# Layers 2 and 3 of a graph network: block-diagonal 128x128 products replaced by four 64x64 quadrant products per pair of chunks

## The chip, the cores and the metric

The kernel runs on one core of a Trainium2 chip. The metric is the device time of one execution in microseconds (us); lower is better. Engines are named as in the profile: PE (TensorE, the matrix engine, with PEld for its weight loads), DVE (VectorE), ACT (ScalarE), POOL (GpSimd) and SP (SyncE, which here issues DMA transfers).

## The reference

There are 100000 nodes with 64 features each, 50000 edges with 64 features, and one graph. All is float32. Cut to what matters:

```python
h = relu(layernorm(x))
sums = segment_sum(edge_attr, src)                 # per node; counts likewise
v_e = sums / maximum(counts, 1)
comb = concat([h, v_e, global_attr[0]])            # 192 features
out = batchnorm(relu(comb @ W1 + b1), g1, bt1)     # mean and variance over all nodes
out = batchnorm(relu(out @ W2 + b2), g2, bt2)      # 64 x 64
out = batchnorm(relu(out @ W3 + b3), g3, bt3)      # 64 x 64
return x + out
```

A batch norm needs the mean and the variance over all nodes before the next layer can start, so each layer is a whole sweep over the nodes with a full stop behind it.

## The kernel before, in words

**Layout.** The activations of all nodes stay in SBUF, in one tensor `Z` of 128 partitions by 50000 columns (`HALF`). Partitions 0 to 63 hold the 64 features of one half of the nodes, partitions 64 to 127 those of the other half. Work goes by chunks of 1024 nodes: a chunk `c` is 512 columns of `Z` (`COLS`, the slice `zc(c)`), 97 of them (`FULL`) and a last one of 336 columns (`tail`), 98 in all. A chunk of x as it lies in DRAM has, in each partition, 8 nodes of 64 features; four 128x128 transposes on PE turn it into the layout of `Z`, and four turn it back at the end.

**Stages.** First the edges are summed into a table in DRAM (up to about 1035 us of the span), beside the layer norm of x. Layer 1 follows (to about 1226 us). Then layer 2, layer 3, and the last stage, which turns the result back, adds x and stores it.

**Layers 2 and 3.** For a layer, `Wb` (layer 2) or `Wa` (layer 3) is a 128x128 block-diagonal matrix: the 64x64 weights stand in its upper left and in its lower right quadrant, and the two other quadrants are zero. PE multiplies one chunk at a time by it (`product`, L1159 to L1165), into PSUM banks 0 to 3 in turn. ACT takes two banks, which are a pair of chunks, with one instruction (`relu`, L989 to L996), adds the bias and writes the pair back into `Z`. DVE then makes the batch-norm sums of each chunk (`see`, L718 to L722, into banks 6 and 7). Banks 0 and 1 serve even pairs, 2 and 3 odd pairs, so the product of a pair waits until ACT has taken the pair two before it. PE's waits are these:

```python
for c in range(4):
    product(c, c, None)
with pe.Fori(1, PAIRS // 2) as k:
    for i in range(4):
        product(4 * k + i, i, 4 * k - 2 + i if i % 2 == 0 else None)
```

There are 48 pairs (`PAIRS`), then the odd chunk 96 and the tail. When a layer's sums are complete, `fold` (L760 to L777 on DVE, with small products on PE and one square root on ACT) turns them into the scale and the bias of the next layer.

**Last stage.** For each chunk ACT applies the third batch norm (`affine`, L1011, into `work` slot 3 or 4), PE turns the chunk back by four transposes into bank 0 or 1 (`turn_back`, L1177 to L1184), DVE adds x (`finish`, L807 to L812), and SP stores the chunk (`store`, L389). x comes a second time from DRAM into three slots of `work`, by `reload_x` (L380 to L383); SP's queue alternates one store and one reload, and the reload of chunk c + 3 waits until DVE has finished chunk c. No scheduler is at work: each engine's order is the order of the code, and the engines meet at semaphores (`a_ready`, `z_ready`, `affine_ready`, `zT_ready`, `out_ready`).

Of the kernel before, what the change touches and what calls it, by code (L numbers as in the profile page):

```python
# [5 lines left out]
ALU = mybir.AluOpType  # L6
# [6 lines left out]
P = 128  # L13
D = 64
# [6 lines left out]
COLS = CH // 2  # L21
# [5 lines left out]
IN_Z = 70  # L27
# [6 lines left out]
def build_kernel(nc, x, src, edge_attr, global_attr, W1, b1, W2, b2, W3, b3, g1, bt1, g2, bt2, g3, bt3, out):  # L34
    N = x.shape[0]
    NE = edge_attr.shape[0]
    FULL = N // CH
    TP = 112
    TG = (N - FULL * CH) // TP
    NC = FULL + 1  # L40
    TCOLS = TP * TG // 2
    HALF = N // 2
    PAIRS = FULL // 2
# [15 lines left out]
    assert LAST_CLEARS >= 0 and GRAINS % 4 == 0 and AHEAD % 4 == 0  # L59
    assert AHEAD <= IN_Z // 2 and (IN_Z // 2 + AHEAD) * COLS <= IN_Z * COLS - GRAIN * ROW  # L60
    LATE = FULL - IN_Z
    assert FULL % 4 == 1 and LATE // 2 < IN_Z // 4

    table = nc.dram_tensor("edge_sums", (TROWS, ROW), F32, kind="Internal").ap()
    table_by_partition = table.rearrange("(p n r) c -> p n (r c)", p=P, r=GRAIN)
# [3 lines left out]
    with ExitStack() as ctx:  # L69
        def sb(name, shape, dt):  # L70
            return ctx.enter_context(nc.sbuf_tensor(name, shape, dt))

        def sem(name):
            return ctx.enter_context(nc.semaphore(name))

        ps = ctx.enter_context(nc.psum_tensor("ps", [P, 8, 512], F32))


        Z = sb("Z", [P, HALF], F32)
# [61 lines left out]
        def wk(i):  # L141
            return work[:, i, :]

        def nodes_of(dram, c, tail=False):
            if tail:
                return dram[FULL * CH:N, :].rearrange("(p g) c -> p (g c)", p=TP)
            return dram[bass.ds(c * CH, CH), :].rearrange("(p g) c -> p (g c)", p=P)

        def zc(c, tail=False, n=1):
            return Z[:, FULL * COLS:HALF] if tail else Z[:, bass.ds(c * COLS, n * COLS)]  # L150
# [9 lines left out]
        def v(i, n=1):  # L160
            return vec[:, i:i + n]
# [11 lines left out]
        x_again = [sem(f"x_again{i}") for i in range(3)]  # L173
# [40 lines left out]
        a_ready = [sem(f"a{i}_ready") for i in (2, 3)]  # L214
# [8 lines left out]
        zT_ready = sem("zT_ready")  # L223
        out_ready = sem("out_ready")
# [32 lines left out]
        def _(sp):  # L257
# [120 lines left out]

            def reload_x(c, s, free, tail=False):
                if free:  # L380
                    sp.wait_ge(out_ready, c - 2)
                n, k = (TP, TG) if tail else (P, NG)
                sp.dma_start(wk(s)[0:n, 0:k * D], nodes_of(x, c, tail)).then_inc(x_again[s], 16)  # L383

            def store(c, tail=False):
                sp.wait_ge(out_ready, c + 1)
                n = TP if tail else P
                k = TG if tail else NG
                sp.dma_start(nodes_of(out, c, tail), wk(FULL % 3)[0:n, 0:k * D] if tail else zc(c)  # L389
                             ).then_inc(out_stored, 16)  # L390

            for c in range(3):
                reload_x(c, c, False)
            with sp.Fori(0, (FULL - 4) // 3) as k:
                for s in range(3):
                    store(3 * k + s)
                    reload_x(3 * k + s + 3, s, True)
            for c in range(FULL - 4, NC):
                store(c, tail=(c == FULL))
                if c + 3 < NC:  # L400
                    reload_x(c + 3, c % 3, True, tail=(c + 3 == FULL))
# [95 lines left out]
        def _(dve):  # L497
# [256 lines left out]
            done = [0]  # L754
# [36 lines left out]
            for layer in (1, 2):  # L791
                ready, seen_sem = z_ready[layer - 1], z_seen[layer - 1]
# [14 lines left out]
            def finish(c, b, s, use, tail=False):  # L807
                n, w = (TP, TG * D) if tail else (P, COLS)
                dve.wait_ge(x_again[s], 16 * (use + 1))
                dve.wait_ge(zT_ready, c + 1)  # L810
                o = wk(s)[0:n, 0:w] if tail else zc(c)
                nc.vector.tensor_tensor(o, ps[0:n, b, 0:w], wk(s)[0:n, 0:w], ALU.add).then_inc(out_ready, 1)  # L812

            with dve.Fori(0, FULL // 6) as k:
                for i in range(6):
                    finish(6 * k + i, i % 2, i % 3, 2 * k + i // 3)
            for c in range(FULL // 6 * 6, NC):
                finish(c, c % 2, c % 3, c // 3, tail=(c == FULL))


# [1 line left out]
        def _(act):  # L822
# [156 lines left out]
            for layer in range(3):  # L979

                act.wait_ge(fold_dve, VAR_READY[layer])
                nc.scalar.activation(v(STD), v(VARC), ACT.Sqrt, bias=v(EPSC)).then_inc(fold_act, 1)
                if layer == 2:
                    break
                act.wait_ge(fold_dve, BIAS_READY[layer])
                bias = v(BIAS2 if layer == 0 else BIAS3)

                def relu(c, b, n=2, tail=False):
                    if tail:  # L989
                        s, d = ps[:, 2, 0:TCOLS], zc(0, True)  # L990
                    elif n == 1:
                        s, d = ps[:, 0, :], zc(c)
                    else:
                        s, d = ps[:, 2 * b:2 * b + 2, :], zc(c, n=2).rearrange("p (b n) -> p b n", b=2)
                    act.wait_ge(a_ready[layer], c + n)
                    nc.scalar.activation(d, s, ACT.Relu, bias=bias).then_inc(z_ready[layer], n)  # L996

                with act.Fori(0, PAIRS // 2) as k:
                    relu(4 * k, 0)
                    relu(4 * k + 2, 1)  # L1000
                relu(FULL - 1, 0, n=1)
                relu(FULL, 1, n=1, tail=True)
# [21 lines left out]
        def _(pe):  # L1024
# [117 lines left out]
            def fold(layer):  # L1142
                pe.wait_ge(fold_dve, MEAN_READY[layer])
                nc.tensor.matmul(ps[:, 5, 0:1], wk(4)[:, 0:P], v(MEAN), start=True, stop=True).then_inc(fold_pe, 1)
                pe.wait_ge(fold_dve, Q_READY[layer])
                nc.tensor.matmul(ps[:, 5, 1:2], wk(4)[:, 0:P], v(Q), start=True, stop=True).then_inc(fold_pe, 1)
                if layer == 2:
                    return
                pe.wait_ge(fold_dve, SHIFT_READY[layer])
                W = Wb if layer == 0 else Wa  # L1150
                if layer == 1:
                    pe.wait_ge(W3_in, 32)
                nc.tensor.matmul(ps[:, 5, 2:3], W[:, :], v(SHIFT), start=True, stop=True).then_inc(fold_pe, 1)

            fold(0)
            for layer in (1, 2):
                W = Wb if layer == 1 else Wa
                pe.wait_ge(fold_dve, WEIGHTS_READY[layer - 1])
                ready, done = a_ready[layer - 1], z_ready[layer - 1]  # L1159

                def product(c, bank, wait, tail=False):
                    w = TCOLS if tail else COLS
                    if wait is not None:
                        pe.wait_ge(done, wait)
                    nc.tensor.matmul(ps[:, bank, 0:w], W[:, :], zc(c, tail), start=True, stop=True).then_inc(ready, 1)  # L1165

                for c in range(4):
                    product(c, c, None)
                with pe.Fori(1, PAIRS // 2) as k:
                    for i in range(4):  # L1170
                        product(4 * k + i, i, 4 * k - 2 + i if i % 2 == 0 else None)
                product(FULL - 1, 0, FULL - 3)
                product(FULL, 2, FULL - 1, tail=True)
                fold(layer)


            def turn_back(c, b, free, tail=False):  # L1177
                n, q = (TP, TG) if tail else (P, NG)
                pe.wait_ge(affine_ready, c + 1)
                if free:  # L1180
                    pe.wait_ge(out_ready, c - 1)
                for j in range(q // 2):
                    ins = nc.tensor.transpose(ps[0:n, b, j * P:(j + 1) * P], wk(3 + b)[:, j * n:(j + 1) * n],  # L1183
                                              ident[:, :])  # L1184
                ins.then_inc(zT_ready, 1)

            turn_back(0, 0, False)
            turn_back(1, 1, False)
            with pe.Fori(1, PAIRS) as k:
                turn_back(2 * k, 0, True)  # L1190
                turn_back(2 * k + 1, 1, True)
            turn_back(FULL - 1, 0, True)
            turn_back(FULL, 1, True, tail=True)

# [23 lines left out]
```

## Time and profile before

| what | us |
|---|---|
| median of 3 runs (lowest to highest) | 1602.32 (1600.12 to 1603.12) |
| the profiled execution: its span, which is also its own time as the profile gives it | 1602.1 |
| PE busy on matmuls, in the span | 1079.3 (67%) |
| DVE busy | 1146.9 (72%) |
| ACT busy | 830.4 (52%) |
| layer 2, first product to last product's stretch (1234 to 1319) | 85.0 |
| layer 3 (1330 to 1415) | 85.0 |
| last stage (1425 to 1602) | 177.0 |

The shares of the whole span say little here, since the stages have different limits. The profile is read stage by stage: which engine never stops in a stretch, and what the others wait for.

### The profile page before, as it was taken

The page shows a single profiled execution, that of the slowest core. Times are in us where ns is not written, and L with a number is a line of the kernel's source. Part 1 is how long each engine was busy: PE and PEld are TensorE (multiplying, and loading weights), DVE is VectorE, ACT ScalarE, POOL GpSimd, SP SyncE. Part 2 cuts the span into 40 slices and gives each one's busy share as a digit, 9 for nine tenths or more (in the row PEclk, how much of TensorE's full clock was granted, in tenths as well). Part 3 has the DMA queues.
Part 4 walks back from the last instruction along what each step waited for, and adds up shares of the span by engine and source line. Part 5 has one row for each costly group of instructions (what it writes and reads, how often), then busy time and mean ns, then how long its engine had stood idle before and what let it go on. Part 6 is the DMA issues. An engine that isn't in the chain of part 4 may idle for free.

```text
span 1602.1 us, 25335 instructions
## 1 busy us (share of the span) xinstructions
PE 1079.3 (67%) x4573; PEld 670.2 (42%) x4621; DVE 1146.9 (72%) x3761; ACT 830.4 (52%) x1866; POOL 813.8 (51%) x640
## 2 busy tenths in 40 slices
PE   2576676666666666666666767088886998966665
PEld 1354454454444444444444544043333443433433
DVE  5788887877788778878876663089997776753333
ACT  7765565555555555556553221056664664644443
POOL 4047777777677677777767777655552000000000
PEclk9977777777777676778777665599998998975555
DMA  9964544544554455556554343277652000029988
GB/s 380 355 200 80 87 80 79 84 83 79 89 89 80 79 86 113 106 106 113 111 105 65 54 48 16 22 221 213 181 146 78 0 0 0 0 87 290 300 292 291
DMA packets 153980, 195.73 MB, mean 122 GB/s; under 512 B 79424, under 2 KB 80272, under 8 KB 153956
## 3 DMA queue, kind: packets, MB, share of 16 engines
q1 hardware_dynamic: 85668, 155.90, 32.1%
q0 software_dynamic: 63104, 13.23, 15.3%
q10 hardware_dynamic: 5184, 26.36, 4.0%
q14 instruction: 18, 0.15, 0.0%
q8 instruction: 6, 0.10, 0.0%
HBM read 123.16 MB, written 72.21 MB: 122 GB/s over the span
## 4 chain that ended last, share of the span: by engine, by line
POOL 30%; DMA 20%; issue 19%; PE 14%; DVE 9%; ACT 4%; DVEq 2%; SPq 1%; ACTq 1%; POOLq 0%
POOL edge_sums L457 27%; DMA edge_sums<-Z 13%; PE ps L1165 11%; DMA work<-in_x_dram 7%; DVE small L703 4%; POOL Z L442 2%; ACT Z L867 2%; DVE Z L812 1%; PE ps L1046 1%; SPq L389 1%; ACTq L890 1%; DVE Z L716 1%; DVE ps L722 1%; DVE Z L508 1%; DVE vec L765 1%
## 5 line engine op out<-in xcount | busy, mean ns | idle before, releaser
L457 POOL DMA_INDIRECT edge_sums<-Z x392 | 620.3, 1582 | 255.5 <-DMA edge_sums<-Z 123.2
L508 DVE TENSOR_SCALAR_CACHE_REDUCE Z<-Z 128x512 bf16<-128x512 int32 (+2 forms) x588 | 516.7, 886 | 7.5 <-PE ps L1048 7.3
L1046 PE MATMUL ps<-Z 128*66 128x512 bf16 (+2 forms) x588 | 176.7, 461 | 250.0 <-POOL Z L442 250.0
L722 DVE BATCH_NORM_STATS2 ps<-Z (+2 forms) x294 | 193.2, 689 | 50.9 <-ACT Z L996 50.9
L867 ACT ACTIVATE Z<-work,small 128x64 f32<-128x64 f32 (+1 forms) x654 | 226.3, 439 | 4.9 <-DVE small L621 4.9
L1046 PEld LDWEIGHTS ps<-Z 128*66 128x66 bf16 (+1 forms) x588 | 78.8, 149 | 335.9 <-POOL Z L442 267.4
L1059 PE MATMUL ps<-Z 128*128 128x66 f32 (+1 forms) x784 | 175.4, 311 | 16.6 <-ACT Z L845 16.2
L1039 PE MATMUL ps<-Z 128*128 128x512 bf16 (+4 forms) x540 | 153.9, 412 | 35.5 <-ACT Z L837 22.2
L1060 PE MATMUL ps<-Z 66*128 66x66 f32 (+1 forms) x784 | 175.5, 311 | 0.0
L1059 PEld LDWEIGHTS ps<-Z 128*128 128x128 f32 (+1 forms) x784 | 149.1, 229 | 41.8 <-issue 20.5
L540 DVE TENSOR_TENSOR Z<-Z 128x256 f32<-128x256 f32 (+1 forms) x98 | 41.5, 423 | 172.4 <-ACT Z L831 172.4
L852 ACT COPY Z<-ps 128x264 f32<-128x264 f32 (+1 forms) x98 | 36.8, 376 | 246.0 <-DMA edge_sums<-Z 224.9
L844 ACT COPY Z<-ps 128x512 f32<-128x512 f32 (+1 forms) x98 | 57.3, 585 | 205.2 <-PE ps L1048 205.2
L442 POOL TENSOR_TENSOR Z<-Z 128x256 bf16<-128x256 f32 (+1 forms) x98 | 125.6, 1282 | 66.9 <-ACT Z L837 66.9
L1183 PE MATMUL ps<-ident,work 128*128 128x128 f32 x391 | 106.1, 427 | 67.6 <-DVE Z L812 57.5
L996 ACT ACTIVATE Z<-ps,vec 128x1024 f32 (+1 forms) x100 | 109.1, 1093 | 70.0 <-PE ps L1165 70.0
L483 POOL TENSOR_TENSOR work<-work,small 128x512 f32<-128x512 f32 x98 | 101.9, 1040 | 84.9 <-DVE small L710 84.9
L812 DVE TENSOR_TENSOR Z<-ps,work 128x512 f32 (+1 forms) x97 | 67.0, 691 | 106.5 <-DMA work<-in_x_dram 95.6
L1060 PEld LDWEIGHTS ps<-Z 66*128 66x128 f32 (+1 forms) x784 | 142.9, 227 | 0.0
L1011 ACT ACTIVATE work<-Z,vec 128x512 f32 (+1 forms) x98 | 79.4, 812 | 91.3 <-PE ps L1183 90.4
L1069 PE MATMUL ps<-ident,Z 128*128 128x128 f32 x391 | 89.5, 373 | 46.4 <-ACT Z L867 46.4
L1121 PE MATMUL ps<-ident,work 128*128 128x128 f32 x391 | 64.6, 288 | 75.6 <-POOL work L483 75.6
(98 smaller groups left out, 1657.3 us busy)
## 6 DMA issues: line engine op xcount, KB each, us to landing
work<-in_x_dram SPq DMA_DIRECT2D x178, 256.0 KB, 3.1
edge_sums<-Z ACTq DMA_DIRECT2D x36, 715.0 KB, 10.4
work<-edge_sums SPq DMA_DIRECT2D x97, 260.0 KB, 2.7
out_dram<-Z SPq DMA_DIRECT2D x97, 256.0 KB, 3.0
Z<-in_src_dram SPq DMA_DIRECT2D x48, 512.0 KB
Z<-in_edge_attr_dram SPq DMA_DIRECT2D x48, 256.0 KB
parked<-Z SPq DMA_DIRECT2D x27, 256.0 KB, 2.1
Z<-parked SPq DMA_DIRECT2D x27, 256.0 KB, 2.7
```

Source lines behind the costliest of these rows:

```text
L442: nc.gpsimd.tensor_tensor(low_one[b][0:n, q, 0:D], rest[h][0:n, :].rearrange("p (j c) -> p j c", j=H), high_mid[b][0:n, q, D:P], ALU.subtr ...
L457: nc.gpsimd.indirect_dma_start(out=table, out_offset=bass.IndirectOffsetOnAxis(ap=target[b][0:n, j:j + 1], axis=0), in_=rows[b][0:n, j * L ...
L508: nc.vector.tensor_scalar(sel[h][0:n, j, first_col * n:H * n].rearrange("q (i p) -> q i p", p=n), cols[:, H * h + first_col:H * (h + 1), : ...
L722: nc.vector.bn_stats(ps[:, 6 + b, bass.ds(k * 6, 6)], zc(c, tail)).then_inc(seen_sem, 1)
L867: ins = nc.scalar.activation(h_tile[b][0:n, g * D:(g + 1) * D], tile[0:n, g * D:(g + 1) * D], ACT.Relu, bias=small[0:n, NSHIFT + b, g:g + ...
L996: nc.scalar.activation(d, s, ACT.Relu, bias=bias).then_inc(z_ready[layer], n)
L1039: nc.tensor.matmul(ps[:, h, q], high_mid[b][0:n, j, :], sel[h][0:n, j, q], start=(j == 0), stop=(j == last))
L1046: nc.tensor.matmul(lo[:, q], low_one[b][0:n, j, :], sel[h][0:n, j, q], start=(j == 0), stop=False)
L1059: nc.tensor.matmul(o, sums_hm[:, q], W1b_hm, start=True, stop=False)
L1060: ins = nc.tensor.matmul(o, sums_lo[0:LOW, q], W1b_lo[0:LOW, :], start=False, stop=True)
L1165: nc.tensor.matmul(ps[:, bank, 0:w], W[:, :], zc(c, tail), start=True, stop=True).then_inc(ready, 1)
L1183: ins = nc.tensor.transpose(ps[0:n, b, j * P:(j + 1) * P], wk(3 + b)[:, j * n:(j + 1) * n], ident[:, :])
```

## The change

Layers 2 and 3 no longer multiply a chunk by the block-diagonal matrix. For a pair of chunks (c, c + 1), PE issues four products with a 64x64 weight each, which use one quadrant of the array each, of 64 input partitions by 64 output partitions, over 512 columns. In what follows the quadrants are called by their input and output partitions: LL (low to low) and HH (high to high) take chunk c; LH (low to high) and HL (high to low) take chunk c + 1. LL and LH write the lower and the upper partitions of the pair's first bank, HH and HL the upper and the lower partitions of its second bank. So the halves of a pair are crossed after layer 2 and, in another way, after layer 3; batch-norm sums don't mind, as both halves hold the same features. The last stage puts the halves back: `finish_crossed` reads them from two banks where they belong. For that, chunk c of a pair can be finished only when both its chunks are turned, chunk c + 1 takes two instructions of half the size, and four banks are used in place of two. The counts on `a_ready` and `out_ready` are doubled. The PE loop over pairs is written out, without a loop. The products of chunk 96 and of the tail stay as they were.

```diff
--- before.py
+++ after.py
@@ -59,7 +59,7 @@
...
-    assert FULL % 4 == 1 and LATE // 2 < IN_Z // 4
+    assert FULL % 12 == 1 and LATE // 2 < IN_Z // 4
...
@@ -378,12 +378,12 @@
 
             def reload_x(c, s, free, tail=False):
                 if free:
-                    sp.wait_ge(out_ready, c - 2)
+                    sp.wait_ge(out_ready, 2 * (c - 2))
                 n, k = (TP, TG) if tail else (P, NG)
                 sp.dma_start(wk(s)[0:n, 0:k * D], nodes_of(x, c, tail)).then_inc(x_again[s], 16)
 
             def store(c, tail=False):
-                sp.wait_ge(out_ready, c + 1)
+                sp.wait_ge(out_ready, 2 * (c + 1))
                 n = TP if tail else P
                 k = TG if tail else NG
                 sp.dma_start(nodes_of(out, c, tail), wk(FULL % 3)[0:n, 0:k * D] if tail else zc(c)
@@ -809,12 +809,29 @@
                 dve.wait_ge(x_again[s], 16 * (use + 1))
                 dve.wait_ge(zT_ready, c + 1)
                 o = wk(s)[0:n, 0:w] if tail else zc(c)
-                nc.vector.tensor_tensor(o, ps[0:n, b, 0:w], wk(s)[0:n, 0:w], ALU.add).then_inc(out_ready, 1)
-
-            with dve.Fori(0, FULL // 6) as k:
-                for i in range(6):
-                    finish(6 * k + i, i % 2, i % 3, 2 * k + i // 3)
-            for c in range(FULL // 6 * 6, NC):
+                nc.vector.tensor_tensor(o, ps[0:n, b, 0:w], wk(s)[0:n, 0:w], ALU.add).then_inc(out_ready, 2)
+
+            def finish_crossed(c, i, s, use):
+
+                def by_half(t):
+                    return t.rearrange("p (j e f) -> p j e f", e=2, f=D)
+
+                b = i // 2 % 2 * 2
+                turned = ps[:, b:b + 2, :].rearrange("p b (j e f) -> p e j b f", e=2, f=D)
+                dve.wait_ge(x_again[s], 16 * (use + 1))
+                if i % 2 == 0:
+                    dve.wait_ge(zT_ready, c + 2)
+                    nc.vector.tensor_tensor(by_half(zc(c)), turned[:, 0], by_half(wk(s)[:, 0:COLS]),
+                                            ALU.add).then_inc(out_ready, 2)
+                    return
+                for e in range(2):
+                    nc.vector.tensor_tensor(by_half(zc(c))[:, :, e, :], turned[:, 1, :, 1 - e, :],
+                                            by_half(wk(s)[:, 0:COLS])[:, :, e, :], ALU.add).then_inc(out_ready, 1)
+
+            with dve.Fori(0, (FULL - 1) // 12) as k:
+                for i in range(12):
+                    finish_crossed(12 * k + i, i, i % 3, 4 * k + i // 3)
+            for c in range(FULL - 1, NC):
                 finish(c, c % 2, c % 3, c // 3, tail=(c == FULL))
 
 
@@ -992,7 +1009,7 @@
                         s, d = ps[:, 0, :], zc(c)
                     else:
                         s, d = ps[:, 2 * b:2 * b + 2, :], zc(c, n=2).rearrange("p (b n) -> p b n", b=2)
-                    act.wait_ge(a_ready[layer], c + n)
+                    act.wait_ge(a_ready[layer], 2 * (c + n))
                     nc.scalar.activation(d, s, ACT.Relu, bias=bias).then_inc(z_ready[layer], n)
 
                 with act.Fori(0, PAIRS // 2) as k:
@@ -1160,35 +1177,42 @@
 
                 def product(c, bank, wait, tail=False):
                     w = TCOLS if tail else COLS
+                    pe.wait_ge(done, wait)
+                    nc.tensor.matmul(ps[:, bank, 0:w], W[:, :], zc(c, tail), start=True, stop=True).then_inc(ready, 2)
+
+                def pair_product(c, bank, wait):
+
                     if wait is not None:
                         pe.wait_ge(done, wait)
-                    nc.tensor.matmul(ps[:, bank, 0:w], W[:, :], zc(c, tail), start=True, stop=True).then_inc(ready, 1)
-
-                for c in range(4):
-                    product(c, c, None)
-                with pe.Fori(1, PAIRS // 2) as k:
-                    for i in range(4):
-                        product(4 * k + i, i, 4 * k - 2 + i if i % 2 == 0 else None)
+                    lo, hi = slice(0, D), slice(D, P)
+                    for rows_of, cols_of, of, to in ((lo, lo, c, bank), (hi, hi, c, bank + 1),
+                                                     (lo, hi, c + 1, bank), (hi, lo, c + 1, bank + 1)):
+                        nc.tensor.matmul(ps[cols_of, to, :], W[rows_of, rows_of], Z[rows_of, of * COLS:(of + 1) * COLS],
+                                         start=True, stop=True).then_inc(ready, 1)
+
+                for c in range(0, FULL - 1, 4):
+                    pair_product(c, 0, c - 2 if c else None)
+                    pair_product(c + 2, 2, c if c else None)
                 product(FULL - 1, 0, FULL - 3)
                 product(FULL, 2, FULL - 1, tail=True)
                 fold(layer)
 
 
-            def turn_back(c, b, free, tail=False):
+            def turn_back(c, i, free, tail=False):
                 n, q = (TP, TG) if tail else (P, NG)
                 pe.wait_ge(affine_ready, c + 1)
                 if free:
-                    pe.wait_ge(out_ready, c - 1)
+                    pe.wait_ge(out_ready, 2 * (c - 2 - i % 2))
                 for j in range(q // 2):
-                    ins = nc.tensor.transpose(ps[0:n, b, j * P:(j + 1) * P], wk(3 + b)[:, j * n:(j + 1) * n],
+                    ins = nc.tensor.transpose(ps[0:n, i, j * P:(j + 1) * P], wk(3 + i % 2)[:, j * n:(j + 1) * n],
                                               ident[:, :])
                 ins.then_inc(zT_ready, 1)
 
-            turn_back(0, 0, False)
-            turn_back(1, 1, False)
-            with pe.Fori(1, PAIRS) as k:
-                turn_back(2 * k, 0, True)
-                turn_back(2 * k + 1, 1, True)
+            for c in range(4):
+                turn_back(c, c, False)
+            with pe.Fori(1, PAIRS // 2) as k:
+                for i in range(4):
+                    turn_back(4 * k + i, i, True)
             turn_back(FULL - 1, 0, True)
             turn_back(FULL, 1, True, tail=True)
 
```

**PE, layer 2, from its first product on.** In a row stand line, operation, output<-inputs, the output's partitions by columns, and waits. `z2_ready` is ACT's count of chunks. Before (the loop body is four products):

```order
L1165 MATMUL ps<-Z,Wb 128x512 [waits fold_dve]
L1165 MATMUL ps<-Z,Wb 128x512 x3
L1169 UNCONDITIONAL_BRANCH
L1169 ISA
L1165 ISA [waits z2_ready]
L1165 MATMUL ps<-Z,Wb 128x512
L1165 ISA
L1165 MATMUL ps<-Z,Wb 128x512
L1165 ISA [waits z2_ready]
```

And of the change:

```order
L1190 MATMUL ps<-Z,Wb 64x512 [waits fold_dve]
L1190 MATMUL ps<-Z,Wb 64x512 x7
L1190 MATMUL ps<-Z,Wb 64x512 [waits z2_ready]
L1190 MATMUL ps<-Z,Wb 64x512 x3
L1190 MATMUL ps<-Z,Wb 64x512 [waits z2_ready]
```

Two products of a pair have become four of half the output partitions; there is still one wait per pair, at its first product, and the branches are gone. PE's program has 767 rows where it had 596.

**DVE, last stage, from its first instruction on.** `x_again0` to `x_again2` count the loads of x into the three slots, `zT_ready` the chunks turned back. Before:

```order
L810 ISA [waits x_again0]
L812 ISA [waits zT_ready]
L812 TENSOR_TENSOR Z<-ps,work 128x512
L810 REGISTER_ALU [waits x_again1]
L812 ISA [waits zT_ready]
L812 TENSOR_TENSOR Z<-ps,work 128x512
```

And of the change:

```order
L823 ISA [waits x_again0]
L824 ISA [waits zT_ready]
L824 TENSOR_TENSOR Z<-ps,work 128x512
L828 ISA [waits x_again1]
L828 TENSOR_TENSOR Z<-ps,work 128x4x64
L828 ISA
L828 TENSOR_TENSOR Z<-ps,work 128x4x64
```

The second chunk of a pair has two instructions of 256 columns for one of 512, and no wait of its own for the transposes, since the first chunk's wait covers both.

## Rows read from the trace of the kernel before

**Rows 1.** Windows of four stages: layer 1, layer 2, layer 3, last stage.

```profile
core 0: us, PE busy (x) PEld busy (x) DVE busy (x) ACT busy (x) POOL busy (x), PEclk, DMA share, GB/s
1050.00:1220.00 170.00, 139.54 (x554) 63.62 (x552) 168.23 (x367) 111.54 (x186) 95.75 (x92) 1.00 0.66 182
1234.00:1319.00 85.00, 84.89 (x193) 36.86 (x194) 59.80 (x94) 52.31 (x47) 0.00 (x0) 0.97 0.00 0
1330.00:1415.00 85.00, 84.48 (x193) 36.55 (x194) 60.15 (x95) 52.33 (x47) 0.00 (x0) 0.97 0.00 0
1425.00:1602.00 177.00, 106.15 (x391) 69.48 (x391) 67.78 (x100) 79.43 (x98) 0.00 (x0) 0.51 0.87 285
```

**Rows 2.** Chain that ended last, 1223 to 1432: start us, us, what.

```profile
1234.11 84.93 PE ps L1165 x192
1319.16 1.12 ACT Z L996
...
1321.13 1.70 DVE ps L722 x3
...
1330.52 84.52 PE ps L1165 x192
```

**Rows 3.** Line L1165, the products: durations ns min/median/max.

```profile
L1165 PEld LDWEIGHTS ps<-Z,Wb x196: 185/190/337, 1234.1 to 1320.4; 128*128 128x128 f32 x196
L1165 PE MATMUL ps<-Z,Wb x196: 446/592/1220, 1234.1 to 1320.7; 128*128 x184, 128*128 128x512 f32 x10, 128*128 128x336 f32 x2
```

**Rows 4.** Timeline at layer 2's start: start us, us, engine line op.

```profile
1234.11 0.50 PEld L1165 LDWEIGHTS ps<-Z,Wb 128*128 128x128 f32 x2 [0.73 <-DVE Wb L789]
1234.11 3.78 PE L1165 MATMUL ps<-Z,Wb 128*128 128x512 f32 x4 [0.64 <-DVE Wb L789]
1235.12 0.34 PEld L1165 LDWEIGHTS ps<-Z,Wb 128*128 128x128 f32 x1 [0.52 <-issue]
1235.98 0.34 PEld L1165 LDWEIGHTS ps<-Z,Wb 128*128 128x128 f32 x1 [0.52 <-issue]
```

**Rows 5.** Timeline in the middle of layer 2.

```profile
1251.49 4.46 PE L1165 MATMUL ps<-Z,Wb 128*128 x10
1251.85 1.29 DVE L722 BATCH_NORM_STATS2 ps<-Z  x2 [0.42 <-ACT Z L996]
1251.92 0.19 PEld L1165 LDWEIGHTS ps<-Z,Wb 128*128 128x128 f32 x1
1252.21 1.11 ACT L996 ACTIVATE Z<-ps,vec 128x1024 f32 x1 [0.60 <-PE ps L1165]
1252.35 0.19 PEld L1165 LDWEIGHTS ps<-Z,Wb 128*128 128x128 f32 x1 [0.24 <-issue]
1252.78 0.19 PEld L1165 LDWEIGHTS ps<-Z,Wb 128*128 128x128 f32 x1 [0.24 <-issue]
1253.46 0.36 PEld L1165 LDWEIGHTS ps<-Z,Wb 128*128 128x128 f32 x2 [0.49 <-issue]
...
1253.93 1.11 ACT L996 ACTIVATE Z<-ps,vec 128x1024 f32 x1 [0.60 <-PE ps L1165]
...
1255.18 0.36 PEld L1165 LDWEIGHTS ps<-Z,Wb 128*128 128x128 f32 x2 [0.50 <-issue]
```

**Rows 6.** Lines of the last stage (1425 to 1602): busy us, mean ns, idle before.

```profile
L1183 PE MATMUL ps<-ident,work 128*128 128x128 f32 x391 | 106.1, 427 | 67.6 <-DVE Z L812 57.5 <-ACT work L1011 8.1
L812 DVE TENSOR_TENSOR Z<-ps,work 128x512 f32 (+1 forms) x97 | 67.0, 691 | 106.5 <-DMA work<-in_x_dram 95.6 <-PE ps L1183 10.8
```

**Rows 7.** Line L540, the DVE additions of 256 columns: durations ns min/median/max.

```profile
L540 DVE TENSOR_TENSOR Z<-Z x98: 413/421/436, 61.9 to 973.2; 128x256 f32<-128x256 f32 x96, 106x256 f32<-106x256 f32 x2
```

**Rows 8.** DVE's timeline at the last stage's start.

```profile
1427.40 0.69 DVE L812 TENSOR_TENSOR Z<-ps,work 128x512 f32 x1 [2.17 <-PE ps L1183]
1428.25 0.69 DVE L812 TENSOR_TENSOR Z<-ps,work 128x512 f32 x1 [0.16 <-PE ps L1183]
```

**Rows 9.** The page's third part: the queue that brings instructions.

```profile
q14 instruction: 18, 0.15, 0.0%
```

## The prediction

> **What bounds the kernel now.** The stage windows come first [rows 1]. In layers 2 and 3 PE is busy for 84.89 and 84.48 of 85.0 us at a granted clock of 0.97 of full speed (the 2.4 GHz level), while ACT has 52 and DVE 60 us of work. The chain says the same: 84.93 and 84.52 us of it lie on PE's products, with a tail of 1.12 us on ACT and 1.70 us on DVE behind [rows 2]. So two stretches, 170 us of 1602.1, are bound by PE. Layer 1 is DVE's (168 of 170 us), and the last stage is the DMA engines' (share 0.87): DVE idles 95.6 us there for x [rows 1, 6].
>
> Inside a layer, each product is two passes, a weight load and a matmul each: 196 of both for 98 chunks [rows 3]. In the middle, ACT takes a pair every 1253.93 - 1252.21 = 1.72 us, four passes of 0.43 us [rows 5]. At the start, at half clock, a pass takes 1235.98 - 1235.12 = 0.86 us [rows 4]. 192 passes at 0.43 are 82.6 us; the 2.3 us left of 84.9 are about six half-clock passes, one and a half pairs. So 46 pairs per layer run at 1.72 us.
>
> Two details decide the change. First, passes start one by one in program order: the weight load of the next begins with the start of the one before it (1251.92, 1252.35, 1252.78 [rows 5]). The two passes of one product stand next to each other and use the same part of the array, so the second can't stream before the first is through. Second, the ring of two bank pairs is nearly closed. A pair's last pass starts at 1251.49 and has streamed by 1251.92; ACT starts at 1252.21 (0.29 later), runs 1.11, and PE's next load for these banks starts at 1253.46, 0.14 after ACT's end [rows 5]. That is 1.54 us from the last streamed column to the load. PE's four passes of the other pair take 1.72, and cover it with 0.18 us to spare, in which the load itself must fall.
>
> **The change part by part.** *Products.* Per pair, two products of two passes become four of two passes, eight passes of 512 columns, each on a quarter of the array. If a pass may start as soon as the pass before it in the program has started and its own quadrant is free, then LL's second pass waits 0.43 us for LL's first and HH's first stands behind it and starts with it; HH's second waits for HH's first, LH's first starts with that, and so on. In units of 0.43, the starts are LL 0 and 1, HH 1 and 2, LH 2 and 3, HL 3 and 4; the next pair's LL starts at 4. At any time two quadrants of four work, and a pair takes four units, 1.72 us, as before. The doubled rate is lost to the order of the passes.
>
> What is lost besides is latency. A pair's last pass now ends at 5 units = 2.15 us, not at 4. The ring becomes 2.15 + 1.54 + the time from the load's start to the first pass. That last time no row shows for a load of 64 columns; from below it is 0, and from above 0.16: the first pass of the layer, 0.86 before the second at 1235.12, streams from about 1234.27, 0.16 after its load began at half clock and 128 columns [rows 4]. I take 0.08, as the new load has half the columns. The ring then is 3.77 us for two pairs, 1.885 per pair (bounds 1.845 to 1.925), against 1.72: +0.165 x 46 x 2 layers = **+15.2 us** (11.5 to 18.9). The half-clock pairs add nothing, since the ring is hidden there. The loads under the passes cost nothing: they take 0.19 us beside a pass of 0.43 and go to another quadrant; if that cover fails, see the fourth case.
>
> That passes start in order is shown here only for passes on the same part of the array. The Trainium skill (TensorE: Matmul & The Clock Gate, "What overlaps and what doesn't") states that matmuls start and end strictly in program order and that only weight loads are pulled ahead; by that rule the sum is the one above. It speaks against the change, and no row here tests it across quadrants.
>
> *Loop written out.* PE's program grows from 596 to 767 rows; the queue that brings instructions moved 18 packets at 0.0% [rows 9], and each matmul streams for 0.43 us, which hides the fetch. 0; without cover PE would stand idle with no releaser.
>
> *Last stage.* The second chunk of a pair costs DVE two additions of 256 columns: 0.42 each, as between SBUF tiles [rows 7], so 0.84 for 0.69, +0.15 on 48 chunks, 7 us of work. It lies under DVE's 95.6 us of waiting for x [rows 6]. Only through the three x slots can it reach the end: the reload of c + 3 waits for the finish of c, and along a slot every second chunk is a split one, so at most 0.15 per 6 chunks, 16 x 0.15 = 2.4 us, if latency alone set the rate; with the DMA engines at 0.87 I take half, 1.2. The first chunk now waits for both transposes, about 0.85 us later (DVE's first two additions start at 1427.40 and 1428.25 [rows 8]); I take 0.8. The four banks let PE turn a pair ahead, and DVE's 10.8 us behind PE [rows 6] may shrink, at best by 3. Together **+2 us** (-3 to +3.5).
>
> *The sum.* 1602.1 + 15.2 + 2.0 = 1619 us against the profiled execution; the median shown, 1602.32, is 0.2 above it. The case's own range is 1610 to 1625.
>
> **The rivals.**
> *Four quadrants at once.* If a pass waits only for its own quadrant, and those behind it go on, a pair takes two units, 0.86 us. The ring is (0.86 + 1.54 + 0.08) / 2 = 1.24 per pair, ACT needs 1.11, and DVE's 1.29 for two chunks [rows 5] ends last: 0.43 saved x 92 pairs = 39.6, less 2: **1565 us**. Eight loads of at most 0.19 are 1.52 us, and would leave 0.20 x 92 = 18: 1586. For it speaks that the quadrants share no weights, inputs or outputs; against it that two passes of one quadrant are neighbours in the program. The Trainium skill (TensorEngine Tiling (Array Packing), "Key Properties") states that tiles run weight loads and matmuls in parallel; by that alone this case is the outcome. No row here has two quadrants.
> *No net change.* Two quadrants run at a time, but so that a pair is still done after four units; then the ring stays as it is, and only the last stage counts: 1604.
> *Loads in the open.* If the load of the next quadrant starts only when the stalled pass before it starts, each of the four changes of quadrant shows it, 0.08 to 0.17: a pair takes 2.04 to 2.40, +0.32 to 0.68 x 92: 1634 to 1667.
> *No overlap at all.* If products of different quadrants don't overlap, or if PE, with half its array idle, is granted the lower clock (0.51 in the last stage, where it only transposes [rows 1]), a pair takes 3.44: +1.72 x 92 = 158: 1762.
>
> **How the numbers follow.** In-order passes 0.38, four at once 0.32, loads in the open 0.13, no net change 0.10, no overlap 0.07. The first leads because rows 5 show the order of starts that it needs; the second follows because that order is seen only where it couldn't be otherwise. The prediction is 1619. For 8 in 10 the range must take in the second case and the near part of the fourth: 1563 to 1642. A measurement of this kernel can tell about 0.2%, 3.2 us: faster 0.32, same 0.10, slower 0.58.
>
> **What would show it.** *Right:* in the middle of layer 2 a pair comes every 1.85 to 1.93 us by ACT's starts, passes start in steps of 0.43 with two sharing a start, layer 2's stretch grows from 85 to about 92.5, and PE waits for ACT once per pair. *Four at once:* ACT's starts 1.3 apart, DVE never idle, the stretch at 62 to 66. *Loads in the open:* steps of 0.5 or more at each change of quadrant, and no wait for ACT. *No overlap:* eight starts of 0.43 per pair. In the last stage DVE should still wait for x, and the stretch stay within 174 to 181. The prediction is wrong if a pair takes less than 1.72 us, or over 1.95.

## The result and the profile after

The changed kernel takes 1551.77 us (median of 4 runs, 1550.2 to 1554.26) where the kernel before took 1601.22 (4 runs, 1599.59 to 1603.12): a ratio of 0.9707, 95% interval 0.9679 to 0.9735. That is 49 us faster, where 1619 was forecast. The profiled execution took 1554.26 us, with a span of 1552.5.

The windows of layer 2, layer 3 and the last stage answer to [rows 1]. They reach from a layer's first product to the end of its last pair's products:

```profile
core 0: us, PE busy (x) PEld busy (x) DVE busy (x) ACT busy (x) POOL busy (x), PEclk, DMA share, GB/s
1229.70:1290.20 60.50, 53.48 (x384) 10.48 (x384) 56.51 (x91) 51.71 (x47) 0.00 (x0) 0.96 0.00 1
1302.30:1362.80 60.50, 52.42 (x384) 10.39 (x384) 56.28 (x91) 50.86 (x47) 0.00 (x0) 0.97 0.00 1
1373.00:1552.50 179.50, 95.35 (x391) 75.68 (x391) 71.15 (x150) 79.27 (x98) 0.00 (x0) 0.51 0.86 281
```

A layer's products take 60.5 us where they took 85, at the same granted clock, and PE no longer works without a stop. Twice as many passes are recorded, 384 per layer, each still as long as a pass of 512 columns. The line of the products answers to [rows 3] (durations in ns, min/median/max):

```profile
L1190 PEld LDWEIGHTS ps<-Z,Wb x384: 129/132/227, 1229.7 to 1289.7; 64*64 64x64 f32 x192
L1190 PE MATMUL ps<-Z,Wb x384: 589/640/1112, 1229.7 to 1290.1; 64*64 64x512 f32 x192
```

How they lie shows in the timeline of the middle of layer 2 (start us, us, engine line op), which answers to [rows 5]:

```profile
1259.32 5.08 DVE L722 BATCH_NORM_STATS2 ps<-Z  x8
1259.71 1.09 PE L1190 MATMUL ps<-Z,Wb 64*64 64x512 f32 x8
...
1259.84 2.31 ACT L1013 ACTIVATE Z<-ps,vec 128x1024 f32 x2 [0.18 <-PE ps L1190]
1261.01 0.21 PEld L1190 LDWEIGHTS ps<-Z,Wb 64*64 64x64 f32 x8 [1.08 <-ACT Z L1013]
...
1262.20 0.21 PEld L1190 LDWEIGHTS ps<-Z,Wb 64*64 64x64 f32 x8 [0.99 <-ACT Z L1013]
1262.33 2.31 ACT L1013 ACTIVATE Z<-ps,vec 128x1024 f32 x2 [0.18 <-PE ps L1190]
1263.50 0.21 PEld L1190 LDWEIGHTS ps<-Z,Wb 64*64 64x64 f32 x8 [1.09 <-ACT Z L1013]
```

All eight weight loads of a pair lie within 0.21 us, less than half a pass, and then PE's loads idle for ACT, once per pair. Two pairs come every 1263.50 - 1261.01 = 2.49 us, 1.245 per pair, where it was 1.72. Cut into short windows, line L1190 alone, the same pair shows its passes by their count (x is the number of instructions that run in the window):

```profile
core 0: us, PE busy (x) PEld busy (x), PEclk, DMA share, GB/s
1261.00:1261.04 0.04, 0.03 (x4) 0.03 (x4) 1.00 0.00 0
1261.04:1261.48 0.44, 0.44 (x4) 0.17 (x8) 1.00 0.00 0
1261.48:1261.52 0.04, 0.04 (x8) 0.00 (x0) 1.00 0.00 0
```

Four passes start within 0.04 us, then none for 0.44, then four more. In the trace the four early passes raise no semaphore and the four late ones raise `a_ready`, in all 96 pairs of the two layers; in the kernel before, it is the second pass of a product that raises it. So the first four are the first passes of LL, HH, LH and HL. In PE's program LL's second pass stands ahead of HH's first. It has been passed by all three.

The two layers are measured best by the start of DVE's `bn_aggr`, which ends a layer's sums: first and last of its three executions enclose layers 2 and 3. Before and after (one row of each kernel's line L765):

```profile
L765 DVE BATCH_NORM_AGGREGATE vec<-ps x3: 2814/2814/2814, 1226.4 to 1418.8; 128x2 f32<-128x588 f32 x3
```

```profile
L765 DVE BATCH_NORM_AGGREGATE vec<-ps x3: 2814/2814/2815, 1222.0 to 1367.2; 128x2 f32<-128x588 f32 x3
```

192.4 us became 145.2: 47.2 us gained. From the third `bn_aggr` to the end it was 1602.1 - 1418.8 = 183.3, and is 1552.5 - 1367.2 = 185.3: 2.0 lost. The spans differ by 49.6; the 4.4 us left lie ahead of layer 2's sums, in the edge stage, which no edit touches. In the profiles of this study layer 1 began anywhere between 1027 and 1042 us, so this part is put down to the execution and not to the change.

### The profile page after: what moved, and what is told of

It is laid out like the page before. It is cut to its first block, busy times and chain, and to the rows that moved or that the text cites. A ratio compares the mean times of both kernels' runs of the same rounds, so it can differ in the third digit from the quotient of the medians.

```text
span 1552.5 us, 25842 instructions
## 1 busy us (share of the span) xinstructions
PE 1011.0 (65%) x5005; PEld 625.1 (40%) x5005; DVE 1147.6 (74%) x3809; ACT 830.0 (53%) x1866; POOL 814.3 (52%) x640
## 4 chain that ended last, share of the span: by engine, by line
POOL 30%; issue 23%; DMA 20%; DVE 14%; DVEq 4%; ACT 3%; PE 3%; SPq 1%; ACTq 1%; POOLq 1%
POOL edge_sums L457 27%; DMA edge_sums<-Z 12%; DMA work<-in_x_dram 7%; DVE ps L722 4%; DVE small L703 4%; POOL Z L442 2%; ACT Z L884 2%; DVE Z L508 1%; DVEq L722 1%; SPq L389 1%; ACTq L907 1%; DVEq L793 1%; PE ps L1063 1%; DVE Z L824 1%; DVE Z L716 1%
## 5 line engine op out<-in xcount | busy, mean ns | idle before, releaser
L1063 PE MATMUL ps<-Z 128*66 128x512 bf16 (+2 forms) x588 | 173.4, 454 | 245.9 <-POOL Z L442 245.9
L722 DVE BATCH_NORM_STATS2 ps<-Z (+2 forms) x294 | 188.4, 687 | 8.3 <-ACT Z L1013 8.1
L1056 PE MATMUL ps<-Z 128*128 128x512 bf16 (+2 forms) x588 | 169.1, 419 | 29.0 <-ACT Z L854 18.8
L540 DVE TENSOR_TENSOR Z<-Z 128x256 f32<-128x256 f32 (+1 forms) x98 | 42.0, 429 | 167.9 <-ACT Z L848 167.9
L1207 PE MATMUL ps<-ident,work 128*128 128x128 f32 x391 | 95.3, 424 | 77.3 <-DVE Z L828 74.6
L973 ACT COPY Z<-ps 128x512 f32 (+1 forms) x98 | 57.4, 585 | 110.7 <-PE ps L1138 110.7
L1207 PEld LDWEIGHTS ps<-ident,work 128*128 128x128 f32 x391 | 75.7, 221 | 96.7 <-DVE Z L828 91.4
```

The costliest lines, as they stand in the source:

```text
L722: nc.vector.bn_stats(ps[:, 6 + b, bass.ds(k * 6, 6)], zc(c, tail)).then_inc(seen_sem, 1)
L1056: nc.tensor.matmul(ps[:, h, q], high_mid[b][0:n, j, :], sel[h][0:n, j, q], start=(j == 0), stop=(j == last))
L1063: nc.tensor.matmul(lo[:, q], low_one[b][0:n, j, :], sel[h][0:n, j, q], start=(j == 0), stop=False)
L1207: ins = nc.tensor.transpose(ps[0:n, i, j * P:(j + 1) * P], wk(3 + i % 2)[:, j * n:(j + 1) * n], ident[:, :])
```

## The experiments

**How far passes overtake: two and four products next to each other in one quadrant.** The theory after the result is that each quadrant has its own queue. The rival keeps a part of my step: the two passes of a product may be parted, but products enter the array in program order. Both kernels split each quadrant's product by columns (S = 2 and S = 4):

```diff
-                        nc.tensor.matmul(ps[cols_of, to, :], W[rows_of, rows_of], Z[rows_of, of * COLS:(of + 1) * COLS],
-                                         start=True, stop=True).then_inc(ready, 1)
+                        for part in range(S):
+                            n = COLS // S
+                            ins = nc.tensor.matmul(ps[cols_of, to, part * n:(part + 1) * n], W[rows_of, rows_of],
+                                                   Z[rows_of, of * COLS + part * n:of * COLS + (part + 1) * n],
+                                                   start=True, stop=True)
+                        ins.then_inc(ready, 1)
```

> The changed kernel, but each of the four products of a pair is two products of 256 columns that stand next to each other in PE's program and use the same quadrant (LL, LL, HH, HH, LH, LH, HL, HL). Theory 1 (each quadrant has its own queue: a product that waits for its quadrant is passed by those behind it): nothing changes, a pair still comes every 1.25 us and the time stays at 1552 (1548 to 1558). Theory 2 (only the two passes of one product are taken apart, while products enter the array in program order, so that a product whose quadrant is busy holds up all behind it): in steps of 0.43 the halves start at 0, 1, 1, 2, 2, 3, 3, 4, the last ends at 5, the ring is (2.15 + 1.54 + 0.09) / 2 = 1.89 per pair, +0.64 x 94 = 60 us: 1612.

> As split2, with four products of 128 columns per quadrant next to each other, so that 8 passes of one quadrant stand ahead of the first of the next. Theory 1 (own queue per quadrant): 1552, up to 1560 if the 8 shorter weight loads per quadrant, 0.13 us each against passes of 0.11, begin to show. Theory 2 (products enter in program order): the last quadrant's first product starts 9 x 0.215 late, a pair takes 12 x 0.215 = 2.58 us, +1.33 x 94 = 125 us: 1677. In between, if a queue per quadrant holds only a few passes.

With two, 1556.11 us (ratio to before 0.9738, 0.9704 to 0.9772), about as the first theory has it: the two layers take 148.0 us by `bn_aggr` where the changed kernel took 145.2, so 3 us are lost. In its trace one pass in each of the four quadrants starts within 0.05 us (1259.31 to 1259.36), though LL's second product stands ahead of HH's first in the program: whole products are overtaken, and not only second passes. With four, 1624.18 us (1.0162, 1.0129 to 1.0195): between the two. Its chain lies on PE again, 97.51 us for 48 pairs, 2.03 per pair with the half-clock start, and 1.97 in the middle by ACT's starts:

```profile
1231.00 97.51 PE ps L1192 x1536
1328.62 1.12 ACT Z L1013
```

So four passes in a row on one quadrant hardly hold up the others, and eight do; or the shorter weight loads were the cause. The next kernel parts these two: the same sixteen products, two per quadrant at a time.

```diff
+                    for half in range(2):
+                        for rows_of, cols_of, of, to in (...):
+                            for part in (2 * half, 2 * half + 1):
+                                ins = nc.tensor.matmul(...)
+                            if half == 1:
+                                ins.then_inc(ready, 1)
```

> As split4, the same 16 products of 128 columns per pair, but in another order: two per quadrant next to each other (4 passes), through all four quadrants, and then the other two of each. split4 took 1624 us, between the theories. If a quadrant takes only a few waiting passes and blocks PE's program behind them, 4 in a row are as harmless as in split2: a pair again near 1.25 to 1.35, 1552 to 1562. If the shorter weight loads are what made split4 slow: 1624 as before, since they are as many and as short.

1555.68 us (0.9744, 0.9711 to 0.9777). The instructions are the same in number and size as in split4; the order alone costs 1624.18 - 1555.68 = 68 us (69 by the two layers, 218.1 and 148.8). A waiting quadrant does block PE's program, but only when more than four of its passes stand in a row. The trace of split4 shows the point: in the middle of layer 2 a new quadrant starts every 0.493 us, each time 6 ns after the fifth of the eight passes of the quadrant before it, so with three of them still to come. Five to seven in a row were not tried, and no run shows where in PE the passes wait.

**One quadrant, two quadrants.** Both keep the number of passes and their columns, and change the quadrants alone:

```diff
-                    for rows_of, cols_of, of, to in ((lo, lo, c, bank), (hi, hi, c, bank + 1),
-                                                     (lo, hi, c + 1, bank), (hi, lo, c + 1, bank + 1)):
+                    for rows_of, cols_of, of, to in ((lo, lo, c, bank), (lo, lo, c, bank + 1),
+                                                     (lo, lo, c + 1, bank), (lo, lo, c + 1, bank + 1)):
```

(for two quadrants: `(lo, lo, c, bank), (hi, lo, c, bank + 1), (lo, lo, c + 1, bank), (hi, lo, c + 1, bank + 1)`).

> The changed kernel with all four products of a pair in the quadrant LL: they read the lower half of the chunks only and write the lower half of both banks, so the upper halves of layers 2 and 3 are left out. Same number of passes, same columns. If the gain comes from four quadrants working at the same time: eight passes of 0.43 in a row, 3.44 us per pair, +2.19 x 94 = 206 us: 1758. If a pass of 64x64 were merely shorter, or PE's issue set the rate: 1552.

> The changed kernel with LL and HL alone: two products in each per pair, which write the lower half of both banks; the upper half of the outputs is left out. If the rate is set by how many quadrants work at a time, a pair takes 4 passes of 0.43 in each quadrant, 1.72 us, and the layers take 96 us each as before the change: 1600. If PE is granted the lower clock, as it was with one quadrant (0.50), 3.44 per pair: 1765.

With two quadrants the kernel takes 1594.14 us, ratio 1.0002 (0.9977 to 1.0027): half the array (LL and HL; no other two were tried) gives the rate of the zero-filled whole one. Its chain has 84.41 us on the products, against 84.93 in [rows 2]:

```profile
1220.98 84.41 PE ps L1190 x384
```

With one quadrant it takes 2088.82 us (1.3082, 1.3028 to 1.3135), not 1758. In 50 us of layer 2, one quadrant and then two:

```profile
1240.00:1290.00 50.00, 50.00 (x60) 13.33 (x59) 9.06 (x14) 8.02 (x8) 0.00 (x0) 0.50 0.00 0
```

```profile
1240.00:1290.00 50.00, 50.00 (x236) 15.87 (x234) 37.74 (x59) 32.31 (x29) 0.00 (x0) 1.00 0.00 1
```

PE is busy throughout in both, but the clock granted with one quadrant is 0.50, the 1.2 GHz level. A pass then takes 50 / 59 = 0.85 us, eight of them 6.8 per pair, and 48 pairs 327 us in place of 60. At the full clock eight passes in a row would take 8 x 0.43 = 3.44 us, 165 us for 48 pairs (an estimate). So of the 267 us that a layer loses, some 105 are the serial order's and 162 the clock's.

**The two parts of the change alone.** First the last stage alone, with whole products as before; then the quadrant products alone, with the last stage as before.

```diff
-                    for rows_of, cols_of, of, to in (...):
-                        nc.tensor.matmul(...).then_inc(ready, 1)
+                    for i in range(2):
+                        nc.tensor.matmul(ps[:, bank + i, :], W[:, :], Z[:, (c + i) * COLS:(c + i + 1) * COLS],
+                                         start=True, stop=True).then_inc(ready, 2)
```

> The new last stage alone: layers 2 and 3 by two whole 128x128 products per pair as before the change, the last stage by finish_crossed, so that halves are put where they don't belong. My term for the last stage: +2 us (-3 to +3.5), 1599 to 1603 beside a before of 1597 to 1602; its stretch from the third batch norm's sums to the end 185, against 183.3. If the split additions or the wait for two transposes cost nothing: 0.

> The quadrant products alone: layers 2 and 3 as changed, the last stage as before the change, so that the crossed halves stay crossed. If the layers make the whole gain: 2 x 23.6 = 47 us below before, ratio 0.970 to 0.972, and slightly below the changed kernel by what the new last stage costs.

The last stage alone: 1598.92 us beside 1595.73, ratio 1.0019 (1.0002 to 1.0036), about 3 us slower. From its third `bn_aggr` to the end it took 185.3 us, as in the changed kernel. The products alone: 1549.12 us, ratio 0.9703 (0.9675 to 0.9732), 47 us faster, with 182.4 us from the third `bn_aggr` to the end. The two account for the change. In the last stage DVE's work is as costed: the split additions of the changed kernel take 420 ns each, and of DVE's 104.8 us of idle time 93.6 are still waits for x (lines of the last stage, which answer to [rows 6]):

```profile
L828 DVE TENSOR_TENSOR Z<-ps,work 128x256 f32 x96 | 36.3, 420 | 51.1 <-DMA work<-in_x_dram 51.1
L824 DVE TENSOR_TENSOR Z<-ps,work 128x512 f32 x48 | 33.2, 692 | 53.7 <-DMA work<-in_x_dram 42.5 <-PE ps L1207 11.2
```

**What bounds the layers now.** In the middle of layer 2 DVE is busy for 50.00 of 50 us, and the chain of the changed kernel runs through DVE's sums:
```profile
core 0: us, PE busy (x) PEld busy (x) DVE busy (x) ACT busy (x) POOL busy (x), PEclk, DMA share, GB/s
1240.00:1290.00 50.00, 43.73 (x324) 8.31 (x320) 50.00 (x82) 44.73 (x41) 0.00 (x0) 1.00 0.00 1
```

My second case took its 1.29 us per pair for the bound. The rival is the ring over two bank pairs, which the prediction put at 1.24. A third pair of banks takes the ring away and leaves DVE as it is:

```diff
-                for c in range(0, FULL - 1, 4):
-                    pair_product(c, 0, c - 2 if c else None)
-                    pair_product(c + 2, 2, c if c else None)
+                for c in range(0, FULL - 1, 6):
+                    for b in range(3):
+                        pair_product(c + 2 * b, 2 * b, c + 2 * b - 4 if c else None)
...
-                with act.Fori(0, PAIRS // 2) as k:
-                    relu(4 * k, 0)
-                    relu(4 * k + 2, 1)
+                with act.Fori(0, PAIRS // 3) as k:
+                    for b in range(3):
+                        relu(6 * k + 2 * b, b)
```

> The changed kernel with three pairs of PSUM banks (0 to 5) for the products of layers 2 and 3 in place of two. If the ring PE, ACT, PE over two bank pairs sets the 1.25 us per pair of the changed kernel (2.49 us for one turn), the ring falls to 0.83 and ACT's 1.11 plus its start, or DVE's two sums, end last: 1.15 to 1.20 per pair, -0.05 to -0.10 x 94: 1543 to 1548. If DVE's sums set the rate, as my second case had it: no change, 1552.

1544.83 us, ratio 0.9672 (0.9645 to 0.9699). A second time, beside the changed kernel on one chip:

> The changed kernel once more, unedited, on the same chip as three_pairs_again, so that the two can be set side by side: ratio 0.968 to 0.974, layers 72.6 us each.

> three_pairs once more beside the changed kernel. Its layers took 69.9 and 70.4 us against 72.6, as DVE's sums, 1.19 us per pair, took over from the ring: 4 to 6 us below after_again. If the difference of the first runs was that of two chips: none.

The changed kernel: 1550.86 us, 0.9706 (0.9688 to 0.9725). Three pairs: 1548.56 us, 0.9694 (0.967 to 0.9719). In whole time the two can't be told apart in these runs. In the layers they can: from first to last `bn_aggr` the changed kernel again took 145.0 us (1224.5 to 1369.5), and three pairs took 140.3 and 139.4 (the row of the first profile):

```profile
L765 DVE BATCH_NORM_AGGREGATE vec<-ps x3: 2814/2814/2815, 1227.2 to 1367.5; 128x2 f32<-128x588 f32 x3
```

So the ring was the bound. With it gone, ACT runs ahead of DVE: in the same 50 us ACT has 48 pairs, where it had 41, and DVE 84 sums, where it had 82.

```profile
1240.00:1290.00 50.00, 46.17 (x364) 9.87 (x356) 49.84 (x84) 47.46 (x48) 0.00 (x0) 1.00 0.00 1
```

At the end of layer 2 ACT is through at 1287.8, and DVE goes on to 1296.6 without a pause:

```profile
1282.90 13.74 DVE L722 BATCH_NORM_STATS2 ps<-Z  x23
...
1286.51 1.25 ACT L1013 ACTIVATE Z<-ps,vec 128x512 f32<-128x512 f32 x2 [0.27 <-PE ps L1181]
```

23 sums in 13.74 us are 0.60 each, 1.19 per pair: that is DVE's real floor. Its records of 0.69 us overlap.

## Why the prediction was wrong, by its own steps

*What bounds the kernel: right.* Layers 2 and 3 were PE's, and nearly the whole change of the time lies there, 47.2 of 49.6 us.

*"Passes start one by one in program order": this step failed.* The forecast let HH's first pass stand behind LL's second. In the trace all four first passes start within 0.04 us and the second ones 0.48 later, so the term of +15.2 us for the two layers came out at -47.2. The row that I read for it, loads that begin with the start of the pass before, came from passes on the same part of the array, where nothing else could be seen; I said so and still gave the step the larger chance. The Trainium skill (TensorE: Matmul & The Clock Gate, "What overlaps and what doesn't") states that matmuls start and end strictly in program order; here HH's first pass starts some 0.47 us ahead of LL's second, so the measurement differs, and decides. The Trainium skill (TensorEngine Tiling (Array Packing), "Key Properties") states that tiles run weight loads and matmuls in parallel; the eight loads in 0.21 us and the four passes at a time agree. The order still matters beyond a few passes, as split4 shows: its 1.97 us per pair lies between the 1.245 of the changed kernel and the 2.58 that strict order would give it.

*The ring: right in mechanism, with the wrong time for the passes in it; its size came out by some luck.* From the last pass to the next load it was priced at 1.54 us. With 0.86 for the passes that gave 1.24 per pair; 1.245 was measured, and three pairs of banks removed it. But two parts of the 1.54 missed in opposite ways. ACT's start follows a pair's last streamed column by about 0.39 us and not 0.29 (the last pass starts at 1261.51 and streams for 0.43; ACT starts at 1262.33). PE's next load follows ACT's end by 0.05 and not 0.14 (1262.15 and 1262.20). Where the 0.10 more come from stays open.

*The second case, four quadrants at once, is what happened; its bound was mis-sized.* It said 1565, as it let DVE end last with 1.29 us per pair, a sum of overlapping records. DVE's floor is 1.19, so the ring ended last: (1.72 - 1.245) x 92 = 43.7 in place of 39.6. Another 1.7 us per layer came at the start, where the first pair needs two half-clock passes in a row and not four: ACT's first start lies 3.91 us behind the first load before (1238.02 - 1234.11) and 2.22 after (1231.92 - 1229.70). 43.7 + 3.4 = 47.1 is what the layers gained. The span of 1552.5 lies 12 below the case's 1565: 4.1 are the ring's, 3.4 the start's, and 4.4 are the edge stage's, which have nothing to do with the case.

*Weight loads under the passes: right.* They take 0.13 us each, eight within 0.21. *The loop written out: right*, no idle time without a releaser appeared on PE beyond 2.4 us in both layers. The 596 and 767 rows count a run of like products as one row; in the code a layer's products grow from 10 to 194. *The last stage: right in its sum*, +2 us costed, 2.0 in the profile and 1.0002 to 1.0036 alone; its two terms of 1.2 and 0.8 were not measured apart, and the wait for PE that might have shrunk did not (11.2 us, 10.8 before).

*The clock.* The case in which half an idle array brings the lower clock did not come: 0.96 and 0.97 in the layers, and 1.00 with two quadrants. With one quadrant it did come.

## What to carry to other kernels

Block-diagonal weights waste the array: where contraction and output are 64 each, four quadrant products for two chunks nearly halve the time of PE's passes, even in float32 with its two passes per product (here some 0.93 us for a pair in place of 1.72, though the ring of banks held the pair at 1.245), if the order of the program goes round the quadrants and doesn't put many passes of one quadrant in a row. Before pricing the gain, close the ring of buffers by hand, and take an engine's floor from start-to-start times of back-to-back instructions, not from the sum of its records. A row that shows an order where no other order was possible is no evidence for that order elsewhere, and a range should be as wide as that.

## What the runs showed of the hardware that was not expected

- Passes in different quadrants of the array overtake each other: four passes in a row on one quadrant cost some 3 us in two layers (148.0 and 148.8 us beside 145.2), eight in a row 68 us more. With eight, the next quadrant started right behind the fifth.
- Two quadrants give a pair every 1.72 us, the rate of whole products on the zero-filled array, at 1.00 of the clock; with one quadrant, busy for 50 of 50 us, the granted clock was 0.50, so its passes took 0.85 us.
- With no idle time recorded on DVE and the chain running through it, DVE was still not the bound: it followed ACT, and its records of 0.69 us overlap so that 0.60 is enough for each. With three pairs of banks the chain lay on PE for 47.59 us of layer 2, and there DVE was the bound.
